# A ring of twelve for the output rows of the expert pairs, apart from the ring of six for their loads

**Trace summary.** One profiled execution on the slowest core, in us unless ns is written; L12 is line 12 of the kernel. 1 busy time (PEld: TensorE's weight loads), 2 busy tenths in 40 slices (PEclk: granted clock), 3 DMA queues, 4 the chain that ended last, 5 costly groups with the idle time before them and its releaser, 6 DMA issues.

```text
span 240.9 us, 5239 instructions
## 1 busy us (share of the span) xinstructions
PE 215.1 (89%) x1616; PEld 162.3 (67%) x1616; DVE 148.9 (62%) x578; ACT 130.6 (54%) x395; POOL 92.5 (38%) x120
## 2 busy tenths in 40 slices
PE   3979999999999999989674997998979979897993
PEld 2857878787878887878563884554545546495772
DVE  0237584887879787989845334654555555425794
ACT  2476587787968697884536013555445444412221
POOL 9000006205446271726576750446344454520000
PEclk9999999999999999999976599999999999997999
DMA  5999999999995627211991007489999992239961
GB/s 167 364 353 247 244 182 261 371 417 420 332 300 162 232 95 222 92 46 62 278 302 35 10 1 186 114 244 324 331 321 309 345 332 87 90 107 423 420 251 65
DMA packets 26489, 55.08 MB, mean 229 GB/s; under 512 B 4069, under 2 KB 14043, under 8 KB 26338
## 3 DMA queue, kind: packets, MB, share of 16 engines
q1 hardware_dynamic: 21506, 39.80, 55.3%
q0 software_dynamic: 4960, 14.99, 16.8%
HBM read 34.25 MB, written 22.76 MB: 237 GB/s over the span
## 4 chain that ended last, share of the span: by engine, by line
PE 54%; DMA 19%; DVE 10%; POOL 6%; issue 5%; ACT 4%; SPq 1%; DVEq 0%; POOLq 0%; ACTq 0%
PE VO L447 13%; PE QK L447 10%; DMA choice_rows<-soft,dest 9%; PE tB L447 8%; PE SC L447 7%; POOL slot_rows L416 6%; PE PX L447 5%; DMA slot_rows<-rows,slot_u 4%; DMA wdn_r<-in_down 4%; PE tA L447 3%; DVE x1T_all L1189 3%; PE X L447 2%; DVE Sst L1200 2%; DVE bnf L1194 1%; DMA wg<-in_wg 1%
## 5 line engine op out<-in xcount | busy, mean ns | idle before, releaser
L416 POOL DMA_INDIRECT slot_rows<-rows,slot_u x48 | 48.0, 1000 | 43.1 <-ACT rows L734 27.1
L438 POOL DMA_INDIRECT choice_rows<-soft,dest x32 | 31.1, 972 | 39.2 <-DVE dest L1181 30.8
L447 PEld LDWEIGHTS QK<-xT,wgu_r 128*128 128x128 f32 x128 | 17.0, 209 | 0.8 <-issue 0.4
L447 PE MATMUL QK<-xT,wgu_r 128*128 128x128 f32 x128 | 17.5, 295 | 0.0
L447 PE MATMUL SC<-wgu_r,Kbd 128*128 128x256 f32 x64 | 15.3, 381 | 2.0 <-ACT wgu_r L734 1.4
L447 PE MATMUL QK<-wgu_r,Sst 128*64 128x192 f32 x128 | 13.9, 338 | 1.4 <-DMA wdn_r<-in_down 1.2
L447 PE MATMUL VO<-wdn_r,wgu_r 128*64 128x32 f32 x256 | 14.8, 224 | 0.0
L447 PEld LDWEIGHTS SC<-wgu_r,Kbd 128*128 128x128 f32 x64 | 12.0, 190 | 4.0 <-issue 2.5
L447 PEld LDWEIGHTS VO<-wdn_r,wgu_r 128*64 128x64 f32 x256 | 13.9, 138 | 1.2 <-issue 0.3
L447 PE MATMUL VO<-wgu_r,Sst 128*64 128x192 f32 x128 | 13.9, 338 | 0.5 <-ACT Sst L734 0.5
L966 DVE COPY_PREDICATED wgu_r<-cst,SC 128x1024 f32<-128x1024 int32 x8 | 10.4, 1304 | 6.4 <-PE SC L447 6.3
(11 more groups left out here) (161 smaller groups left out, 531.7 us busy)
## 6 DMA issues: line engine op xcount, KB each, us to landing
wgu_r<-in_gup SPq DMA_DIRECT2D x32, 384.0 KB, 6.8
wdn_r<-in_down SPq DMA_DIRECT2D x32, 192.0 KB, 8.1
wgu_r<-choice_rows SPq DMA_DIRECT2D x8, 768.0 KB, 9.0
slot_rows<-filler SPq DMA_DIRECT2D x1, 4384.0 KB, 28.0
late<-slot_rows SPq DMA_DIRECT2D x32, 137.0 KB, 5.6
choice_rows<-zeros POOLq DMA_DIRECT2D x4, 768.0 KB, 12.1
choice_rows<-zeros POOLq DMA_DIRECT2D x2, 1536.0 KB, 13.1
late<-in_x SPq DMA_DIRECT2D x1, 1024.0 KB, 9.5
```

What stands on the lines that cost most here:

```text
L416: pool.indirect_dma_start(slots, bass.IndirectOffsetOnAxis(ap=slot_u[par][:, k:k + 1], axis=0), rows[par][:, :], None, bounds_check=last_slot,
L438: pool.indirect_dma_start(parts, bass.IndirectOffsetOnAxis(ap=dest[q][:, :], axis=0), eo[q][:, :], None, bounds_check=last_part, oob_is_er ...
L447: return pe.matmul(o, a, b, start=start, stop=stop, skip_group_check=True)
```

**Old kernel.**

| | before |
|---|---|
| time, median of 3 runs | 243.41 us (242.36 to 246.04) |
| the profiled execution | 242.73 us, span 240.9 us |
| PE / DVE / ACT / POOL busy | 89% / 62% / 54% / 38% |
| mean granted TensorE clock | 0.964 |
| pair stage | about 146 to 210 us |
| VectorE (L1175) waiting for puts in it | 5.2 us in 8 waits, the longest 1.3 us |
| ring weight loads in it | 13 pairs, 384 KB and 192 KB each |
| choice_rows zero fill (L397) | 6 DMA issues, 707 / 769 / 915 ns (min / median / max) |
| VectorE's first use of the fc behind the fill | 44.24 us; no idle time from there to 51.55 us |

**Computes.**

```python
x = _layernorm(x + attn(x))          # 16 heads of 16, chunks of 64, decayed state
scores = softmax(xf @ gate_w.T)
topk_w, topk_idx = top_k(scores, K)  # K = 6 of E = 64
...
gx = xp[buf_tok]                     # (E, CAP, 256): the rows sent to each expert
gu = einsum('ech,ehi->eci', gx, gate_up_proj)
g, u = split(gu, 2)
eo = einsum('eci,eih->ech', silu(g) * u, down_proj) * buf_w[..., None]
routed = zeros.at[buf_tok].add(eo)   # back to the tokens
out = _layernorm(x + routed + shared_expert(x))
```

**Change tried.** The output rows (`eo`), the row weights (`wsel`), the selected destinations (`dsel`, `dest`) and the put semaphores (`d_put`) get twelve places (PUT = 12). Eight row places lie in `soft` and one each in EQ, EK, sigm and Dc, buffers of the tile stage. The loaded rows stay in a ring of six. The zero fill is tied to the put semaphores: it becomes twelve DMAs of four rows for each partition, in pieces of two rows, where it was six DMAs of six or twelve rows in pieces of three.

```diff
+PUT = 12
...
-        wsel = sb("wsel", [P, GXR])
-        dsel = sb("dsel", [P, GXR])
-        dest = [sb(f"dest{b}", [P, 1], U32) for b in range(GXR)]
-        eo = [soft[:, b // 2, b % 2 * HID:(b % 2 + 1) * HID] for b in range(GXR)]
+        wsel = sb("wsel", [P, PUT])
+        dsel = sb("dsel", [P, PUT])
+        dest = [sb(f"dest{b}", [P, 1], U32) for b in range(PUT)]
+        eo = [soft[:, b // 2, b % 2 * HID:(b % 2 + 1) * HID] for b in range(PUT - 4)] \
+            + [EQ[:, :], EK[:, :], sigm[:, :], Dc[:, :, :].rearrange("p u s -> p (u s)")]
...
-        d_put = [sem(f"d_put{k}") for k in range(GXR)]
+        d_put = [sem(f"d_put{k}") for k in range(PUT)]
...
         def put_done(k, h):
-            return h * (16 * RING // GXR) + (k // GXR + 2) * 16
+            return h * (16 * RING // PUT) + (k // PUT + 2) * 16
...
             def fill_choice_rows():
                 pool.wait_ge(s["zero"], 1)
                 pool.wait_ge(s["prefilled"], 16)
-                for k in range(GXR):
-                    a, b = k * T // P // GXR, (k + 1) * T // P // GXR
-                    pool.dma_start(parts.rearrange("(p a) n -> p a n", p=P)[:, a * K:b * K, :].rearrange("p (a b) n -> p a (b n)", b=3),
-                                   zeros[:, :].unsqueeze(1).to_broadcast([P, (b - a) * K // 3, 3 * HID])).then_inc(d_put[k], 16)
+                n = T * K // P // PUT
+                for k in range(PUT):
+                    pool.dma_start(parts.rearrange("(p a) n -> p a n", p=P)[:, k * n:(k + 1) * n, :].rearrange("p (a b) n -> p a (b n)", b=2),
+                                   zeros[:, 0:2 * HID].unsqueeze(1).to_broadcast([P, n // 2, 2 * HID])).then_inc(d_put[k], 16)
...
                 if alive(p, NP):
-                    r = k % GXR
+                    r, w = k % GXR, k % PUT
                     dve.wait_ge(d_gx[r], slot_loads(k, h))
 
-                    dve.wait_ge(d_put[r], put_done(k - GXR, h))
+                    dve.wait_ge(d_put[w], put_done(k - PUT, h))
```

More of the change, by code:

```diff
@@ L360, in _ @@
                     q += 1
-            for k in range(GXR):
-                sp.wait_ge(d_put[k], 16 * (1 + len(range(k, NP, GXR))))
+            for k in range(PUT):
+                sp.wait_ge(d_put[k], 16 * (1 + len(range(k, NP, PUT))))
             for m in range(NT):
@@ L433, in put @@
                 if k >= 2:
-                    q = (k - 2) % GXR
+                    q = (k - 2) % PUT
                     pool.wait_ge(s["dest"], p - 1)
@@ L920, in pair_step @@
                 if alive(p - 2, NP):
-                    q, r = k % 2, (k - 2) % GXR
+                    q, r = k % 2, (k - 2) % PUT
                     act.wait_ge(s["dn"], p - 1)
                     act.wait_ge(s["wd"], p - 1)
-                    act.wait_ge(d_put[r], put_done(k - 2 - GXR, h))
+                    act.wait_ge(d_put[r], put_done(k - 2 - PUT, h))
                     act.activation(eo[r][:, :], DNb[q][:, 0:HID], ACT.Copy, scale=wsel[:, r:r + 1]).then_inc(s["ev"], 1)
@@ L1169, in pair_step @@
                 if alive(p, NP):
-                    r = k % GXR
+                    r, w = k % GXR, k % PUT
                     dve.wait_ge(d_gx[r], slot_loads(k, h))
-                    dve.wait_ge(d_put[r], put_done(k - GXR, h))
+                    dve.wait_ge(d_put[w], put_done(k - PUT, h))
                     ecol = cst[:, bass.ds(C_ECOL + p, 1)]
                     dve.scalar_tensor_tensor(junk[:, :], gx[:, r, ICOL:ICOL + K], ecol, gx[:, r, WCOL:WCOL + K],
-                                             ALU.is_equal, ALU.mult, accum_out=wsel[:, r:r + 1]).then_inc(s["wd"], 1)
+                                             ALU.is_equal, ALU.mult, accum_out=wsel[:, w:w + 1]).then_inc(s["wd"], 1)
                     dve.wait_ge(s["wd"], p + 1)
                     dve.scalar_tensor_tensor(junk[:, :], gx[:, r, ICOL:ICOL + K], ecol, gx[:, r, DCOL:DCOL + K],
-                                             ALU.is_equal, ALU.mult, accum_out=dsel[:, r:r + 1]).then_inc(s["dsel"], 1)
+                                             ALU.is_equal, ALU.mult, accum_out=dsel[:, w:w + 1]).then_inc(s["dsel"], 1)
                     dve.wait_ge(s["dsel"], p + 1)
-                    dve.tensor_scalar(dest[r][:, :], dsel[:, r:r + 1], float(NOWHERE), None, ALU.add).then_inc(s["dest"], 1)
+                    dve.tensor_scalar(dest[w][:, :], dsel[:, w:w + 1], float(NOWHERE), None, ALU.add).then_inc(s["dest"], 1)
             run_pairs(dve, pair_step)
```

**Effect.** The kernel now needs 2.8% more time.

The changed kernel took 249.64 us in the median of four runs (248.18 to 250.77); the kernel before, run beside it, 244.72 us over four runs (242.36 to 249.32). The ratio is 1.0275, with a 95% interval of 1.0176 to 1.0374: slower, by about 6.7 us; whether by more than 2% the interval leaves open.

A forecast was written before the change was run, and what follows sets the result against it. It took TensorE as the bound in the tile stage and full DMA engines as the limit in the pair stage. 243.4 + 3.1 - 0.8 = 245.7 us, stated as 245.2 us, 8 in 10 between 241.8 and 247.6 us.

The forecast's parts named there:

- fc about 4.4 us later: Tile stage, GpSimd: six more zero-fill issues of 0.72 to 0.77 us each move the fc products by about 4.4 us.
- x1s would end at 55.2 us: Tile stage, VectorE: with fc late, x1s ends at 51.6 + 3.6 = 55.2 us; TensorE's transpose of it began at 52.12 us.
- VectorE ran without a gap from its first use of fc: Tile stage before the change: VectorE first used fc at 44.24 us, then ran without a gap to x1s at 51.23 us.
- TensorE stands 3.1 us once: Tile stage: TensorE is the bound, stands 3.1 us once for late x1s, and nothing gives this back.
- some of the stall may be absorbed: Allowance on the 3.1 us TensorE stall, given for saying 245.2 us where the sum was 245.7 us.
- gain 0.8 us of the 5.2 us: Pair stage: the ring of twelve removes 5.2 us of VectorE's put waits, but only 0.8 us is gained with DMA full.
- the put waits turn into weight waits: Pair stage: bytes stay the same, weight loads issued earlier land nearly when they did, so TensorE waits for weights instead.
- The way to the other side: VectorE makes up late fc, DMA queue does not limit the pair stage, TensorE's 4 us of put waits go: 239.8 us.

**Why the prediction was wrong.**

The prediction was 245.2 us, no change beyond 2%, with a range of 241.8 to 247.6 us. Measured were 249.64 us, slower by 2.75% (1.76 to 3.74%).

**The main cause.** The kernel is slower because the zero fill of `choice_rows` (the experts' output rows in HBM) became twelve DMA issues on GpSimd instead of six. They take 8.89 us of that engine instead of 4.63 us, and stand in its queue ahead of two tiny products, fc, that the attention needs. fc came 5.97 us later, VectorE waited 5.00 us for it, and TensorE stood still and then ran at half its clock, 6.35 us late in all. Three runs show it. With the twelve fills alone and the ring of six the kernel took 251.78 us, ratio 1.0375. With the full change but the fills behind the fc products it took 244.97 us, ratio 1.0068. With the ring of twelve and the six fills of before it took 243.94 us, ratio 1.0044.

**What was right.** The mechanism was foreseen: six more issues, fc about 4.4 us later from them (measured 4.26 us), VectorE with little slack, x1s (normalised rows that TensorE transposes) late, TensorE idle. That x1s would end at 55.2 us was 1.3 us too early, mainly because the fill had begun 1.70 us late; it ended at 56.49 us. The reading that VectorE ran without a gap from its first use of fc was not exact: it had been idle for 0.25 us before 45.22 us, and x1s started 4.85 us late where the first use of fc was 5.21 us late.

**The step that failed** is the term "TensorE stands 3.1 us once". Measured, it was 6.35 us, in three parts:

- 2.73 us from the issues themselves, near the 3.1 us of the forecast. This is the 4.43 us by which the transpose was late, less the next part, and so an estimate.
- 1.70 us more (4.43 us in all), because in this execution the fill began 1.70 us later than in the trace of before. Its start waits for a DMA that landed between 28.0 and 30.9 us after its issue in the traces taken. With six issues such a late start cost nothing: a kernel with six fills from 40.13 us kept TensorE busy 8.00 of 8 us from 52 to 60 us. With twelve it falls through in full, since the slack is spent: with the ring of six and twelve fills, the fill began 0.64 us later than in the changed kernel and the transpose 0.65 us later. The forecast took one trace's start as fixed.
- 1.92 us from the clock. Around idle times of 2.17 and 1.25 us TensorE's granted clock fell to 0.50, 1.2 GHz, and the four gate matmuls (`tB`) took 2.08 us instead of 1.13 us. With the ring of six and twelve fills this part was 3.07 us. The forecast counted the stall and not what follows it.

The sentence "some of the stall may be absorbed" was wrong as well: TensorE is busy for all of the 40 us behind (60 to 100 us), and 6.3 us were still missing at the last tile.

**The pair stage** was forecast to gain 0.8 us of the 5.2 us that VectorE waited for puts (GpSimd's writes of finished rows), because the DMA engines are full. The reason held, and that little would come of it held too: the ring of twelve alone has a ratio of 1.0044 (0.9954 to 1.0134), so no gain can be seen, and a cost of up to 1.3% is not excluded. The forecast had the put waits turn into weight waits. That was half of it: inside the stage TensorE's waits for weights grew from 1.2 to 2.1 us, and waits for row loads came up from nothing to 2.7 us. When the 13 ring loads of weights in this stage were halved, the kernel with the ring of six had no put waits and took 237.38 us, and the one with the ring of twelve took 237.38 us as well. The waits belonged to the full queue and not to the length of the ring.

In the profiled execution the pair stage also took 66.9 us from the first transpose to the last down-projection, where it took 64.0 us before. Its first 6 us ran at the lower clock: the first eight gate-and-up matmuls took 1.55 us instead of 0.87 us. The kernel with the fills behind fc had the clock at 1.00 from 146 to 157 us and took 63.2 us for the stage. The ring of twelve with six fills had 0.84 there and 66.8 us, and yet the same time as the kernel before within the interval. So the drop and the longer stage come and go with the ring of twelve, and how much of the measured 6.7 us they hold was not separated.

**The way to the other side** that the prediction named, 239.8 us, needed a queue that is not the limit (and 243.4 us less its 4 us of waits would be 239.4 us). The trace after, with a DMA share of 1.05 to 1.06 until the weights were in, shows it was.

**What to carry to other kernels.**

- When a ring's length also sets how many DMAs some earlier step issues, price that step first. Here twelve semaphores asked for twelve fills, and the order of the issuing engine's queue decided the outcome: the work behind the issues could come about 1.5 us late (fc was 5.97 us late, TensorE's transpose 4.43 us) before TensorE stood. Put short work that others wait for ahead of a run of issues.
- A wait for a DMA in a stretch where the DMA engines are full can be a symptom. Here a longer ring moved it to other DMAs, and fewer bytes took it away.
- A forecast of a TensorE stall of some us should hold the slower matmuls behind it too, and should ask how much of the slack the start of the blocking work already uses up from one execution to another.

**What the runs showed of the hardware.**

- Twelve issues of 512 KB took 725 ns each on GpSimd in the median (745 ns on average), six of 768 or 1,536 KB took 769 ns in the median. Between these sizes it was the number of issues that counted. Six DMAs of 256 bytes, which gave the further put semaphores their first count, still took 0.49 us each (2.94 us for six).
- The time of an issue on GpSimd says nothing of the transfer: the twelve fills landed 15.1 us after their issue in the median. The Trainium skill, "Perfetto Trace Analysis", section "DMA Instruction — SWDGE (GPSIMD)", says that the recorded end is where the descriptors are made and not where the data has moved. This trace agrees, with 0.745 us on the engine against 15.1 us to landing.
- TensorE's clock fell to 0.50 around two idle times of 2.17 and 1.25 us and was back at 1.00 from 62 us on; the matmuls in it took almost twice their time (2.08 against 1.13 us). A stall that made the transpose 4.43 us late cost 6.35 us. In a second trace of the same stall (twelve fills, ring of six) a lateness of 5.08 us cost 8.15 us.
